# Early keys of one quad laid out on ScalarE, first loads split over two queues, last unit in two banks, new engine orders

**Trace summary.** The page is one execution under the profiler, slowest core; times in us unless marked ns, Lnnn a source line. Parts: engine busy times, 40 slices in busy tenths (PEclk is TensorE's granted clock), DMA queues, the critical chain, the costliest instruction groups (busy, mean ns, idle before and its releaser), DMA issues. The chain is left out here.

```text
span 115.8 us, 2580 instructions; the slowest of 8 cores (114.7 to 115.8 us)
## 1 busy us (share of the span) xinstructions
PE 106.7 (92%) x879; PEld 85.1 (74%) x879; DVE 77.3 (67%) x197; ACT 81.3 (70%) x191; POOL 69.6 (60%) x121
## 2 busy tenths in 40 slices
PE   5959999999999999999979999999999969999960
PEld 2425667387786676587757969998989959999950
DVE  5475999987589999780762854869997963333322
ACT  3728877979934523587778947777779958888860
POOL 7719569499999999433314052556444566575770
PEclk9999999999999999999999999999999999999997
DMA  2999996133500000000000000000000000000001
GB/s 32 198 280 307 295 349 256 37 71 71 116 0 6 0 0 0 0 6 0 0 0 6 0 0 0 6 0 0 3 0 3 6 21 24 0 0 6 0 0 45
DMA packets 3608, 6.20 MB, mean 54 GB/s; under 512 B 363, under 2 KB 2956, under 8 KB 3212
## 3 DMA queue, kind: packets, MB, share of 16 engines
q1 hardware_dynamic: 3180, 5.65, 17.4%
q10 hardware_dynamic: 416, 0.39, 1.3%
HBM read 5.00 MB, written 0.26 MB: 45 GB/s over the span
## 5 line engine op out<-in xcount | busy, mean ns | idle before, releaser
L387 POOL TENSOR_TENSOR xt<-xt,probs 128x256 f32<-128x256 f32 x33 | 24.1, 730 | 20.4 <-ACT probs L537 16.2
L688 DVE TENSOR_REDUCE mx<-banks 128x2 f32<-128x768 f32 (+3 forms) x24 | 24.5, 1043 | 4.4 <-PE banks L907 4.1
L491 ACT ACTIVATE probs<-banks 128x768 f32<-128x768 f32 (+1 forms) x24 | 20.5, 891 | 8.8 <-PE banks L926 8.8
L1004 PE MATMUL banks<-wd_raw,probs 128*128 128x128 f32 x136 | 20.9, 277 | 1.7 <-DVE probs L758 1.7
L758 DVE TENSOR_TENSOR probs<-probs,banks 128x256 f32<-128x256 f32 x34 | 14.0, 419 | 12.6 <-PE banks L1004 11.4
L537 ACT ACTIVATE probs<-banks,comb 128x128 f32<-128x128 f32 x62 | 19.3, 367 | 2.2 <-PE banks L1004 0.7
L1004 PEld LDWEIGHTS banks<-wd_raw,probs 128*128 128x128 f32 x136 | 17.9, 190 | 2.1 <-ACT probs L537 1.3
L376 POOL TENSOR_SCALAR_AFFINE_SELECT probs<-probs 128x256 f32<-128x256 f32 x32 | 12.0, 407 | 11.1 <-ACT probs L491 10.8
L904 PE MATMUL banks<-k_stack,q_stack 128*128 128x512 f32 (+1 forms) x44 | 14.9, 420 | 0.0
L926 PE MATMUL banks<-qm_stack,k_stack 128*128 128x256 f32 (+1 forms) x96 | 14.8, 288 | 0.0
L926 PEld LDWEIGHTS banks<-qm_stack,k_stack 128*128 128x128 f32 x96 | 12.6, 190 | 1.1 <-ACT probs L491 0.4
(11 more groups left out here) (138 smaller groups left out, 216.6 us busy)
## 6 DMA issues: line engine op xcount, KB each, us to landing
wg_raw<-in_wg SPq DMA_DIRECT2D x1, 1088.0 KB, 10.4
wu_raw<-in_wu SPq DMA_DIRECT2D x1, 1088.0 KB, 13.5
wd_raw<-in_wd SPq DMA_DIRECT2D x1, 1088.0 KB, 15.6
k_stack<-rot SPq DMA_DIRECT2D x4, 128.0 KB, 2.7
proj_sb<-in_proj SPq DMA_DIRECT2D x1, 277.0 KB, 5.2
xt<-in_x SPq DMA_DIRECT2D x2, 128.0 KB, 5.2
trig_sb<-in_trig ACTq DMA_DIRECT2D x1, 256.0 KB, 6.1
trig_sb<-in_trig SPq DMA_DIRECT2D x1, 256.0 KB, 7.2
```

What stands on the lines that cost most here:

```text
L387: pool.tensor_tensor(y, y, ye[:, n % BUFFERS, :], ALU.add).then_inc(pool_sum, 1)
L491: act.activation(probs[h][:, g % 2, 2 * p:2 * p + 2, 512 * b:512 * b + width], two_banks("col", h, g, b, p)[:, :, 0:width], ACT.Exp, scale ...
L688: v.tensor_reduce(mx_of, src, AX.X, ALU.max).then_inc(dve_rows, 1)
L1004: last = mm(bank("down", n)[:, P * t:P * (t + 1)], hid[:, n % BUFFERS, P * t:P * (t + 1)], wd_gb[:, n % NF, :], start=True, stop=True)
```

**Old kernel.**

| what | value |
|---|---|
| time, median of 3 (lowest to highest) | 117.51 us (117.31 to 118.0) |
| profiled execution: time, span | 117.73 us, 115.8 us |
| busy PE, DVE, ACT, POOL | 106.7, 77.3, 81.3, 69.6 us |
| granted TensorE clock of the cores | 0.994 to 1.0 |
| dummy matmuls (L825) | 31, 10.1 us busy |
| DMA | 6.20 MB, mean 54 GB/s |

**Reference program.**

```python
# per core: x is 512 x 128, 16 heads of 8, 16 experts (8 chosen) and one shared expert
mod = (silu(c) @ wmod).reshape(6, 1, 128)          # sa, ca, ga, sb, cb, gb
h = layernorm(x) * (1 + ca) + sa
ckv = gelu(h @ wkv + bkv);  v = ckv @ wv + bv
q = gelu(rope(h @ wqr + bqr));  k = gelu(rope(h @ wkr + bkr))
attn = softmax(causal(q @ k.T / sqrt(8)))          # per head
x = x + ga * (attn @ v @ wo + bo)
h = layernorm(x) * (1 + cb) + sb
w = top-8 of sigmoid(h @ gate_w.T) + bias, normalised, * 2.826
y = sum_e w[e] * down_e(silu(gate_e(h)) * up_e(h)) + shared(h)
x = x + gb * y
```

**Change tried.** Quad 1 of the early keys is laid out by ScalarE in four activations, one per lane, each with a scale of 0 or 1 and a bias per partition (`klbias`, four new columns of `proj`). The first tile of x goes out on the SP queue and the second on the ACT queue, each ahead of half of `first` and half of `proj`; the early half of `trig` moves to the SP queue. The last expert unit writes its two token tiles into two PSUM banks with a signal after each. The scheduler gets other durations, other weights, a settling time after a need on the same engine, and a last step, so that the orders of all engines are new. Waits on `x_loaded[0]`, `first_loaded` and `proj_loaded` go from 16 to 32. The diff, cut to its core:

```diff
+ACT_QUAD = 1
...
-PROJ_COLS = PROJ_KLANE + LANES
+PROJ_KLBIAS = PROJ_KLANE + LANES
+PROJ_COLS = PROJ_KLBIAS + LANES
...
+        def last_down(t):
+
+            return banks[:, bank_of["down", HALVES * NF - 1][t], 0:P]
...
+                if at == (0, ACT_QUAD):
+                    return act_early, LANES
...
-            sp.dma_start(xt[:, 0:HN, :], rows[:, 0:HN, :]).then_inc(x_loaded[0], 16)
-            sp.dma_start(proj_sb[:, :], proj_in).then_inc(proj_loaded, 16)
+
+            sp.dma_start(xt[:, 0:1, :], rows[:, 0:1, :]).then_inc(x_loaded[0], 16)
+            sp.dma_start(first_sb[0:P // 2, :], first_in[0:P // 2, :]).then_inc(first_loaded, 16)
+            sp.dma_start(proj_sb[0:P // 2, :], proj_in[0:P // 2, :]).then_inc(proj_loaded, 16)
+            sp.dma_start(trig_sb[:, :, half(0)], trig[:, :, half(0)]).then_inc(trig_loaded[0], 16)
             sp.dma_start(xt[:, HN:NT, :], rows[:, HN:NT, :]).then_inc(x_loaded[1], 16)
...
-            sp.wait_ge(dve_keys, QUADS)
+            sp.wait_ge(dve_keys, QUADS - 1)
...
-            act.dma_start(first_sb[:, :], first_in).then_inc(first_loaded, 16)
-            act.dma_start(trig_sb[:, :, half(0)], trig[:, :, half(0)]).then_inc(trig_loaded[0], 16)
+            act.dma_start(xt[:, 1:HN, :], x.rearrange("(n p) e -> p n e", p=P)[:, 1:HN, :]).then_inc(x_loaded[0], 16)
+            act.dma_start(first_sb[P // 2:P, :], first_in[P // 2:P, :]).then_inc(first_loaded, 16)
+            act.dma_start(proj_sb[P // 2:P, :], proj_in[P // 2:P, :]).then_inc(proj_loaded, 16)
...
+            def early_keys(g):
+
+                act.wait_ge(pe_keys, stack_no["keys"][0, g] + 1)
+                act.wait_ge(proj_loaded, 32)
+                for c in range(LANES):
+                    act.activation(k_stack[:, g, c, 0:HT], bank("keys", 0, g)[:, 0:HT], ACT.Identity,
+                                   bias=klbias[:, c:c + 1], scale=klane[:, c:c + 1]).then_inc(act_early, 1)
...
+                    if step[1] == 0:
+                        early_keys(step[2])
+                    else:
+                        later_keys(step[2])
...
-            dve.wait_ge(pe_down, n + 1)
             for t in range(HN):
-                cols = slice(t * P, (t + 1) * P)
-                v.scalar_tensor_tensor(out=xn[:, HN + t, :], in0=bank("down", n)[:, cols], scalar=comb[:, HN + t, NE - 1:NE],
+                dve.wait_ge(pe_last, t + 1)
+                v.scalar_tensor_tensor(out=xn[:, HN + t, :], in0=last_down(t), scalar=comb[:, HN + t, NE - 1:NE],
                                        in1=y_sum[:, HN + t, :], op0=ALU.mult, op1=ALU.add).then_inc(dve_out, 1)
...
+                elif g == ACT_QUAD:
+                    wait(act_early, LANES)
...
-                    last = mm(bank("down", n)[:, P * t:P * (t + 1)], hid[:, n % BUFFERS, P * t:P * (t + 1)], wd_gb[:, n % NF, :], start=True, stop=True)
-                last.then_inc(pe_down, 1)
+                    dst = last_down(t) if n == HALVES * NF - 1 else bank("down", n)[:, P * t:P * (t + 1)]
+                    last = mm(dst, hid[:, n % BUFFERS, P * t:P * (t + 1)], wd_gb[:, n % NF, :], start=True, stop=True)
+                    if n == HALVES * NF - 1:
+                        last.then_inc(pe_last, 1)
+                if n < HALVES * NF - 1:
+                    last.then_inc(pe_down, 1)
...
+SETTLE = dict(pe=0, act=90, dve=150, pool=60, sp=0)
...
-    ("attend", 0): 2000, ("attend", 1): 3000, ("ckv", 0): -41750, ("ckv", 1): 11750, ("col", 0): -40250, ("col", 1): 250,
-    ("epilogue", 0): -1500, ("keys", 1): 5000, ("mask", 0): -22500, ("mask", 1): 9000, ("queries", 0): 1750, ("route", 0): 13500,
-    ("row", 0): -3250, ("row", 1): 80250, ("setup", 0): 23000, ("split", 1): 16000, ("turn", 0): 64500, ("turn", 1): -20000,
-    ("values", 0): 5250, ("values", 1): -6500, ("weigh", 0): 8500, "exp_table": 17000, "gated_weights": 11000, "gates": -7000,
-    "high_weights": 6000, "kv": -63000, "low_weights": 14250, "mods": -8750, "silu_table": -4000, "spread": -13250, "weigh": 250,
-    "wo": 15750, "zeros": 16500,
+    ("attend", 0): 10750, ("attend", 1): 250, ("ckv", 0): -9000, ("ckv", 1): -11500, ("col", 0): -1750, ("col", 1): 18250,
+    ("epilogue", 0): 18250, ("keys", 0): -2500, ("keys", 1): -10750, ("mask", 0): 1000, ("mask", 1): 1250, ("queries", 0): 14250,
+    ("queries", 1): -1000, ("route", 0): 10250, ("row", 1): 45500, ("setup", 0): 41500, ("setup", 1): 16500, ("split", 0): 0,
+    ("split", 1): 3750, ("turn", 0): 17500, ("turn", 1): -2000, ("values", 1): -30000, ("weigh", 0): 10750, "exp_table": 12250,
+    "gated_weights": 19750, "gates": -15500, "high_weights": 41250, "keys": -16000, "kv": -12000, "queries": -2000, "signs": -4500,
+    "silu_table": -11750, "spread": 36250, "wo": -7250, "zeros": 14250,
...
-        at = add("dve", 1000 if h == 0 else 900, ("stats", h), at=(3900, 10000)[h])
-        at = add("dve", 1400, ("rstd", h), at)
-        at = add("dve", 580, ("normed", h), at)
+        at = add("dve", (1060, 950)[h], ("stats", h), at=(3600, 10000)[h])
+        at = add("dve", (1250, 1400)[h], ("rstd", h), at)
+        at = add("dve", 520, ("normed", h), at)
...
-            eng, ns = ("act", 280) if h else ("dve", 420 if g in DMA_QUADS else 1250)
+            eng, ns = ("act", 280) if h else ("act", 1080) if g == ACT_QUAD else ("dve", 400 if g in DMA_QUADS else 1190)
...
-                    rows.append(add("dve", (680, 1220, 960, 1220)[t], ("row", h, g, t, p), pe,
+                    rows.append(add("dve", (610, 1140, 920, 1150)[t], ("row", h, g, t, p), pe,
                                     splits[q - 2] if q >= 2 else None, empties=pe))
...
-        downs.append(add("pe", 430, ("down", n), hid[n], gated[e // PIECE], takes=1))
+            gate = add("dve", 340, ("gated", n), gate)
+        hid.append(add("dve", 340, ("hidden", n), gate, downs[n - 3] if n >= 3 else None, empties=gate_up))
+        downs.append(add("pe", 430, ("down", n), hid[n], gated[e // PIECE], takes=1 + (n == HALVES * NF - 1)))
...
+    ends = add("dve", 700, ("end",), downs[-1], summed[-1])
...
-            at = max([free[eng] + switch, soonest[key]] + [end[a] + LATENCY[eng] * (a[0] != eng) for a in needs[key]])
+            at = max([free[eng] + switch, soonest[key]] + [end[a] + (SETTLE[eng] if a[0] == eng else LATENCY[eng]) for a in needs[key]])
...
-    return trig, kbias, klane
+    return trig, kbias, klane, kbias * klane
```

More of the change, by code:

```diff
@@ L92, in adaln_block @@
         bqk = proj_sb[:, PROJ_BQK:PROJ_BKV]
-        kbias, klane = proj_sb[:, PROJ_KBIAS:PROJ_KLANE], proj_sb[:, PROJ_KLANE:PROJ_COLS]
+        kbias, klane, klbias = proj_sb[:, PROJ_KBIAS:PROJ_KLANE], proj_sb[:, PROJ_KLANE:PROJ_KLBIAS], proj_sb[:, PROJ_KLBIAS:PROJ_COLS]
         wg_raw, wu_raw, wd_raw = (sb(f"{w}_raw", [P, NF, P]) for w in ("wg", "wu", "wd"))
@@ L165, in adaln_block @@
         pe_queries, act_queries, pe_keys, dve_keys = sem("pe_queries"), sem("act_queries"), sem("pe_keys"), sem("dve_keys")
-        dve_zero, act_zero, act_keys, keys_laid = sem("dve_zero"), sem("act_zero"), sem("act_keys"), [sem(f"keys{h}_laid") for h in range(HALVES)]
+        dve_zero, act_zero, act_early, act_keys, keys_laid = sem("dve_zero"), sem("act_zero"), sem("act_early"), sem("act_keys"), [sem(f"keys{h}_laid") for h in range(HALVES)]
         pool_signs, act_signs = sem("pool_signs"), sem("act_signs")
@@ L177, in adaln_block @@
         pe_gu, act_th, dve_p, dve_hid = sem("pe_gu"), sem("act_th"), sem("dve_p"), sem("dve_hid")
-        pe_down, act_ye, pool_sum, dve_out = sem("pe_down"), sem("act_ye"), sem("pool_sum"), sem("dve_out")
+        pe_down, pe_last, act_ye, pool_sum, dve_out = sem("pe_down"), sem("pe_last"), sem("act_ye"), sem("pool_sum"), sem("dve_out")
         block = ctx.enter_context(nc.Block())
@@ L340, in gated_output @@
                 pool.wait_ge(pe_xT, HALVES)
-                pool.wait_ge(x_loaded[0], 16)
+                pool.wait_ge(x_loaded[0], 32)
                 pool.wait_ge(x_loaded[1], 16)
@@ L417, in _ @@
             act.activation(identr[:, :], ident[:, :], ACT.Copy).then_inc(act_const, 1)
-            act.wait_ge(first_loaded, 16)
+            act.wait_ge(first_loaded, 32)
             act.activation(cs_cols[:, :], first_sb[:, FIRST_C:FIRST_C + 1].broadcast_to([P, P]), ACT.Silu).then_inc(act_cs, 1)
@@ L549, in _ @@
                 elif step[0] == "keys":
-                    later_keys(step[2])
+                    if step[1] == 0:
+                        early_keys(step[2])
+                    else:
+                        later_keys(step[2])
                 elif step[0] == "values":
@@ L761, in _ @@
                 if step[0] == "stats":
-                    dve.wait_ge(x_loaded[step[1]], 16)
+                    dve.wait_ge(x_loaded[step[1]], (32, 16)[step[1]])
                     norm_stats(xt, half_tiles(step[1]), *ln1[step[1]])
@@ L835, in _ @@
             wait(act_cs, 1)
-            wait(first_loaded, 16)
+            wait(first_loaded, 32)
```

(67 more changed lines are left out.)

**Estimate beforehand.** The prediction took DVE to bound the path up to about 22 us and PE the later half. From 117.5 us it took 0.5 (load), 1.2 (key layout) and 0.1 (end), new orders zero: 115.7 us, range 113.9 to 117.5 us.

**Effect.** Run time went down by 3.4%.

The kernel takes 113.66 us (median of 4, 113.51 to 113.81) against 117.66 us for the one before (now median of 4, 117.31 to 118.0): a ratio of 0.966, with a 95% interval of 0.9626 to 0.9695. The profiled execution took 113.59 us, with a span of 111.6 us on its slowest core.

What follows compares the result with a forecast made beforehand.

Steps and rivals of the forecast that it cites:

- the new orders: Order of steps on all engines: counted as zero, with a spread of 1 to 1.5 us either way.
- the operations moved: Gain forecast from the load, the key layout and the end of the kernel: 1.8 us won.
- the 14.86 of 15 us that PE was busy from 60 to 75 us: Later half: PE busy time, read as PE holding that half.
- Key layout: After the projections: quad 1's layout, half of 2.47 us, goes to ScalarE, taking 1.2 us off DVE.
- a nearly full DVE as the limit of the stage: Early part: the path runs through DVE to about 22 us; from 32 to 45 us it is busy 12.07 of 13.
- what comes off early can be kept to the end: Early part: time taken off before both DVE and PE are full can be kept to the end.
- Loads: Start: x goes first on both queues; a third of DVE's 1.54 us idle time is won, 0.5 us.
- Two banks for the last unit: End: the last DVE step waited on GpSimd's sum, not PE, so two banks bring at most 0.1 us.
- The feared side: Later half: new orders place a wait on PE, three more microseconds idle, giving 118.7 us; slower by over 0.5%: 0.10.

**Why the prediction was wrong.**

It forecast 115.7 us, between 113.9 and 117.5 us; the kernel took 113.66 us. The direction was right, and the step that failed is the one that counted the new orders as zero, with a spread of 1 to 1.5 us. They are the main cause of the gain. In the median span of the cores at full clock (granted clock 0.99 and more), which went from 115.2 to 111.2 us by the whole change, the new orders alone, with old loads, old key layout and a single last bank, gave 112.4 us: 2.8 of the 4.0 us. The other part of the forecast, 1.8 us from the operations moved, came to about 1.2 us, and only beside the new orders.

- **Where the gain of the orders is made.** With the new orders only behind the end of attention the cores took 112.4 us, with the new orders only up to there 114.8 us, against 115.1 us. The gain is thus made behind the end of attention, and the waits that went lie where the expert units run beside the second half's residual, norm and routing: there the orders of before let PE's weight loads wait for 3.2 us between 66 and 96 us, the new late part for 1.0 us. The prediction took the 14.86 of 15 us that PE was busy from 60 to 75 us as a sign that PE had nothing left to win later. The window was too early: from 75 to 105 us PE was busy for 28.3 of 30 us before, and its weight loads, which show gaps that overlapping matmul times hide, for only 27.2 us, against 29.5 us after.
- **One wait by itself.** One swap on DVE, the product of unit 17 ahead of the last routing step, took the cores from 115.1 to 114.15 us and PE's wait of 1.1 us away. So this wait was worth about what it lasted. The new orders get rid of the same wait in another way: they leave that product behind the routing and have PE do the gate and up matmuls of three units in a row while DVE routes. Which of their moves make up the 2.7 us of the late part was not separated.
- **Key layout, counted at 1.2 us.** Put on ScalarE in the orders of before it won nothing (ratio 0.9992, 0.9962 to 1.0022): DVE then stood idle for 1.03 us, waiting for projections that PE had queued behind a key stack whose bank the first layout frees. With that stack moved behind the projections three of four rotations started earlier, and the time stayed all the same (ratio 0.9997, 0.9978 to 1.0016), so what else holds the stage is open. In the new orders putting it back on DVE cost about 0.6 us (111.8 against 111.2 us). The step read a nearly full DVE as the limit of the stage, and it was one of several engines that wait for each other; that what comes off early can be kept to the end did not hold in the orders of before. The Trainium skill, Perfetto Trace Analysis, section "Optimizing Scalar/DVE Operations", says that with DVE saturated, moving work to ScalarE may make sense. Here it paid only once the orders used the time.
- **Loads, counted at 0.5 us.** Alone in the orders of before they took the time from 118.56 to 118.18 us, a ratio of 0.9976 (0.9952 to 1.0001), and the cores at full clock from 115.2 to 114.9 us; a lead of 0.46 us at the first norm was gone 12 us later. With the new orders the loads and the two banks together took the cores from 112.4 to 111.8 us. So the size was about right for the two terms together, but only beside the orders.
- **Two banks for the last unit, counted at 0.1 us.** Not tried by itself. The last DVE step still stands idle for 1.15 us until GpSimd's sum is done, as before, so the reading stands.
- **The feared side** was a new wait on PE in the later half. Its waits there became shorter: with the new late orders 1.0 us in place of 3.2 us.

The sum of the runs, in cores at full clock: 115.2 to 112.4 us by the orders, to 111.8 us by loads and banks, to 111.2 us by the key layout.

**What to carry to other kernels.**

Where the order of steps is generated anew, the orders need a term of their own in the sum: read, stage by stage up to the end, what each engine waits for, and where every matmul has a weight load of its own, take PE's fullness from the loads as well, since overlapping matmuls hide gaps (14.40 against 13.45 of 15 us here). Time taken off an engine at 96% busy can be worth nothing while it waits for its neighbours in turn, so change the operation and the order together, and splice old and new orders at a stage's border to see which half pays. Several small moves in one run can cancel: the routing swap alone won 0.95 us on the cores at full clock, and nothing when three moves on PE, two of them pairing attention products, came with it.

**What the runs showed of the hardware that was not expected.**

Small DVE instructions can last as long as a GpSimd sum that is under way. Timeline of the kernel before, core 1, GpSimd and then DVE:

```profile
77.60 0.73 POOL L387 TENSOR_TENSOR xt<-xt,probs 128x256 f32<-128x256 f32 x1 [0.87 <-ACT probs L537]
```

```profile
77.78 0.58 DVE L611 TENSOR_SCALAR root<-mv 128x2 f32<-128x2 f32 x1
```

With the late orders new, core 5, the same instruction beside no sum (the one before it ended at 75.43 us):

```profile
75.77 0.17 DVE L611 TENSOR_SCALAR root<-mv 128x2 f32<-128x2 f32 x1
```

The 0.58 us end at 78.36 us, 0.03 us behind the sum's end at 78.33 us. A routing step showed the same, in the kernel before, core 1, GpSimd and then DVE:

```profile
91.10 2.47 POOL L387 TENSOR_TENSOR xt<-xt,probs 128x256 f32<-128x256 f32 x3 [1.38 <-ACT probs L537]
```

```profile
91.11 0.77 DVE L736 SCALAR_TENSOR_TENSOR chosen<-eg,score 128x32 f32<-128x32 f32 x1
```

In the kernel after the same step takes 0.19 us. Both long forms stand on all eight cores of the kernel before, and neither on any core of the kernel after. The Trainium skill, SBUF — State Buffer, section "SBUF: two separate sides", says that DVE and GpSimd share a port pair as an exclusive lock: a GpSimd instruction, or a DVE instruction in a two-port mode or with two SBUF inputs against a GpSimd instruction that reads SBUF, gets the pair for its whole length, and the other waits. These rows agree with it, but no run here isolates it, nor what it adds to the late gain.

The arrival of x differed by core: in the kernel before the first norm started between 3.76 and 4.87 us on the eight cores. With x first on two queues it started at 3.24 us on seven of them and at 3.54 us on the eighth, and the slowest core is what the time measures.
